# Self attention of a decoder layer: its queries in four quarters of 8 heads instead of two halves of 16

## The chip, the cores and the metric

One Trainium2 chip, all 8 cores. Each core runs the same program on one of the 8 sequences of the batch; nothing is exchanged between cores. The time is device microseconds of the slowest core. The kernel before takes 154.66 us, the median of 3 runs (154.33 to 154.79).

A core has TensorE (PE: matmuls and, through the identity, transposes), VectorE (DVE), ScalarE (ACT), GpSimd (POOL) and SyncE (SP, which only issues the DMAs here). Each runs its own list of instructions in order; semaphores tie the lists together.

## The reference

```python
x = x + self_attention(layernorm(x), Wq, Wk, Wv, Wo)         # the stage that changes
x = x + cross_attention(layernorm(x), context, Wq, Wk, Wv, Wo)
x = x + ffn(layernorm(x), ...)

def self_attention(x, Wq, Wk, Wv, Wo):       # T = 128, E = 512, 32 heads of 16, 8 key heads
    q, k, v = x @ Wq.T, x @ Wk.T, x @ Wv.T
    q = q * cos + rotate_half(q) * sin       # RoPE; likewise k
    scores = q_h @ k_g.T / 4, causal mask    # 4 query heads h share one key head g
    out = softmax(scores) @ v                # per head
    return out @ Wo.T
```

x is 128 x 512 per core and everything is f32. The weights of the cross attention (xk, xv, q0 to q7, o0 to o7) are 512 x 512 chunks of 1 MB.

## The kernel before, in words

The order of the work is written out by hand, one list for each engine.

**Precision.** Most products run on values split into a high part (rounded to fp32r) and a low part (the remainder). For the weights, `hi_w` is made by ACT or POOL from a chunk in `raw`, and `lo_w` by POOL (line 355) or DVE (line 1025). `weight_product` (lines 424, 425, 429) is three matmuls for each tile of 128 rows: hi x hi, hi x lo, lo x hi. A tile of a weight can only be used once its low part is there (`g_wlo`).

**Self attention, up to the scores.** The queries are made in two halves of 16 heads (`self_queries`, line 478: 4 matmuls of 256 columns each in plain f32, which the trace records as 8). Half 0 is rotated by DVE (`rotate`, lines 1076 and 1079, then 1098), half 1 is copied out of its bank by ACT (`rope_a`, line 872) and rotated by POOL (lines 365 to 371). A rotated query of 16 numbers is stacked with itself as (hi, lo, hi, 0) in `q_stack`, 64 numbers for each head (lines 1101, 1103, 869, 894, 378), so that one fp32r product over 64 rows gives the precise score. `turn_query_stacks(k)` transposes 8 heads of the stack at a time, ACT or DVE copies the result to `QTs`. The keys go the same way into `Kbd`, block by block: `keys_turned(n, r)` on ACT and one copy on DVE (line 1107).

**Scores to output.** There are 8 groups j of 4 heads. `self_scores(j)`: the mask goes into a bank (line 510), then the two score matmuls (line 520), in three banks in turn. DVE takes the maximum (line 1115), ACT the four exponentials into `s_p` (line 887, two buffers), DVE the sums (line 1122, group 7 by ACT's accumulator), PE transposes `s_p` (`self_turn`), and ACT (even j) or DVE (odd j) copies that to `s_PT` (six buffers). `self_values(pack)` (line 545) multiplies by the values, in packs of groups (0,1,2,3), (4,5,6) and (7). Then the reciprocals of the sums (lines 1135 and 1137), turned by PE, copied by ACT to `s_recT`, scale the result into `OT_f` (line 1154), which is multiplied by Wo (line 598, the "so" product).

**What fills the gaps.** The keys of the cross attention's context need only the context: `context_keys(n)` for the 4 tiles of xk stand between the groups, behind `self_turn` of groups 4, 6, 7 and at the end. Their tiles are split by POOL (tiles 2, 3: both parts; then the low parts of tiles 0, 1, whose high parts ACT makes inside the stage), behind POOL's rotation of half 1 and the low part of the context (`cTl`, line 374). Behind xk POOL splits xv, then the low parts of q0, then it waits for the second layernorm (`deviation(2)`, line 333), and goes on with q1.

Of the kernel before, what the change touches and what calls it, by code (L numbers as in the profile page):

```python
# [36 lines left out]
SCORES = (3, 4, 7)  # L37
ST = 64
# [3 lines left out]
PACKS = ((0, 1, 2, 3), (4, 5, 6), (7,))  # L42
PT_BUFS = 6
# [40 lines left out]
EARLY_POOL_HI = tiles("xk", 2, 3) + tiles("xv")  # L84
EARLY_ACT = [tiles("xk", 0, 1), tiles("q0") + tiles("q1") + tiles("q2"), tiles("o0")]
EARLY_POOL = [tiles("xk", 2, 3) + tiles("xk", 0, 1) + tiles("xv") + tiles("q0"), tiles("q1") + tiles("q2") + tiles("o0", 0, 1),
# [45 lines left out]
def decoder_layer(nc, x_rope, ctx_t, weights, gamma, beta, out):  # L132
    with ExitStack() as stack:
# [57 lines left out]
        s_p = sb("s_p", [2, SG, P])  # L191
# [65 lines left out]
        def turned_copied(j):  # L257

            return (a_sPT, v_sPT)[j % 2], j // 2 + 1
# [62 lines left out]
        def _(gp):  # L322
# [36 lines left out]
            q3, b3 = (t[:, KEYS:].rearrange("p (h d) -> p h d", d=SD) for t in (rope_a[:], rope_b[:]))  # L359
            r3 = q_rot[:, KEYS:].rearrange("p (h d) -> p h d", d=SD)  # L360
            HD = SD // 2
            gp.wait_ge(a_q1, 1)
            for n in range(2):
                sin3 = rope_n[:, 3 * SD + n * HD:3 * SD + (n + 1) * HD].unsqueeze(1).to_broadcast([P, SH // 2, HD])
                gp.tensor_tensor(b3[:, :, n * HD:(n + 1) * HD], q3[:, :, (1 - n) * HD:(2 - n) * HD], sin3,
                                 ALU.mult).then_inc(g_rope, 1)
            gp.wait_ge(g_rope, 2)
            gp.tensor_tensor(q3, q3, rope_n[:, 2 * SD:3 * SD].unsqueeze(1).to_broadcast([P, SH // 2, SD]),
                             ALU.mult).then_inc(g_rope, 1)
            gp.wait_ge(g_rope, 3)  # L370
            gp.tensor_tensor(r3, q3, b3, ALU.add).then_inc(g_qrot, 1)
# [37 lines left out]
        def _(pe):  # L409
# [82 lines left out]
            pe.wait_ge(*loaded("sq"))  # L492
# [9 lines left out]
            turn_query_stacks(1, bank[6])  # L502

            def self_scores(j):
                bk = bank[SCORES[j % 3]]
                if j >= 3:

                    pe.wait_ge(a_sexp, j - 2)
                pe.wait_ge(a_const, 2)
# [14 lines left out]
            def self_turn(j):  # L524
# [24 lines left out]
            for j in range(3):  # L549
                self_scores(j)  # L550

            pe.wait_ge(*loaded("skv"))
            self_keys_values(1, bank[2], pe_sv)

            CTX_KEYS_IN = (4, 6, SKV - 1)
# [10 lines left out]
            for j in range(SKV):  # L567
                if 3 <= j + 2 < SKV:
# [819 lines left out]
```

## Time and profile before

| | |
|---|---|
| median of 3 runs | 154.66 us |
| the profiled execution's own time | 154.56 us |
| its span on the slowest core (core 5) | 152.8 us |
| spans of the other cores | 151.9 to 152.4 us |
| PE busy | 140.2 us (92%) |
| DVE, ACT, POOL busy | 106.4, 110.5, 95.1 us |
| self attention: first query matmul to "so" product | 9.84 to 35.53 us |

1.76 us of the execution's time lie outside the span. The granted clock is 0.99 to 1.00 on every core. Read the slices of PE first: they are at 9 for nearly the whole kernel, except in the first quarter, where they go down to 6.

```profile
PE   7779969969999999999999999999999999899970
```

### The profile page before, as it was taken

The page shows a single profiled execution, that of the slowest core. Times are in us where ns is not written, and L with a number is a line of the kernel's source. Part 1 is how long each engine was busy: PE and PEld are TensorE (multiplying, and loading weights), DVE is VectorE, ACT ScalarE, POOL GpSimd, SP SyncE. Part 2 cuts the span into 40 slices and gives each one's busy share as a digit, 9 for nine tenths or more (in the row PEclk, how much of TensorE's full clock was granted, in tenths as well). Part 3 has the DMA queues.
Part 4 walks back from the last instruction along what each step waited for, and adds up shares of the span by engine and source line. Part 5 has one row for each costly group of instructions (what it writes and reads, how often), then busy time and mean ns, then how long its engine had stood idle before and what let it go on. Part 6 is the DMA issues. An engine that isn't in the chain of part 4 may idle for free.

```text
span 152.8 us, 2384 instructions; the slowest of 8 cores (151.9 to 152.8 us)
## 1 busy us (share of the span) xinstructions
PE 140.2 (92%) x798; PEld 115.7 (76%) x798; DVE 106.4 (70%) x200; ACT 110.5 (72%) x267; POOL 95.1 (62%) x92
## 2 busy tenths in 40 slices
PE   7779969969999999999999999999999999899970
PEld 5559746637688888888888888888888877779960
DVE  2436859663531394799899878697788996896434
ACT  4117799559974469889999898998999852688200
POOL 7200997999699939634366662546626964799401
PEclk9999999999999999999999999999999999999997
DMA  5999999994006289997395794956929991000002
GB/s 147 189 361 343 335 328 294 174 283 172 0 4 193 84 264 232 287 350 245 92 281 178 247 251 116 285 204 179 288 62 309 268 281 62 6 0 0 0 0 69
DMA packets 5051, 28.50 MB, mean 187 GB/s; under 512 B 560, under 2 KB 816, under 8 KB 2096
## 3 DMA queue, kind: packets, MB, share of 16 engines
q1 hardware_dynamic: 5040, 28.36, 63.3%
q8 instruction: 6, 0.10, 0.2%
q14 instruction: 5, 0.04, 0.1%
HBM read 28.10 MB, written 0.26 MB: 186 GB/s over the span
## 4 chain that ended last, share of the span: by engine, by line
PE 74%; ACT 9%; DVE 7%; DMA 5%; issue 1%; SPq 1%; DVEq 0%; ACTq 0%
PE bank L424 14%; PE bank L429 14%; PE bank L425 14%; PE bank L413 6%; DMA raw<-w_sq_dram 5%; ACT s_p L887 4%; PE bank L677 4%; PE bank L687 3%; PE bank L663 2%; PE bank L662 2%; PE bank L598 2%; PE bank L666 2%; PE bank L683 2%; PE bank L684 2%; PE bank L545 2%
## 5 line engine op out<-in xcount | busy, mean ns | idle before, releaser
L355 POOL TENSOR_TENSOR lo_w<-raw,hi_w 128x512 fp32r<-128x512 f32 (+1 forms) x61 | 80.1, 1336 | 33.2 <-DVE lo_w L1025 22.9
L824 ACT ACTIVATE hi_w<-raw 128x512 fp32r<-128x512 f32 (+1 forms) x86 | 48.4, 638 | 0.0
L1025 DVE TENSOR_TENSOR lo_w<-raw,hi_w 128x512 fp32r<-128x512 f32 x31 | 23.5, 792 | 0.0
L424 PE MATMUL bank<-hi_w,xTh 128*128 128x512 f32 (+1 forms) x52 | 21.0, 405 | 0.2 <-ACT xTh L824 0.2
L425 PE MATMUL bank<-lo_w,xTh 128*128 128x512 f32 (+1 forms) x52 | 19.9, 384 | 0.0
L429 PE MATMUL bank<-hi_w,xTl 128*128 128x512 f32 (+1 forms) x52 | 18.3, 385 | 0.0
L958 ACT ACTIVATE x_p<-bank,x_nb 128x256 f32<-128x256 f32 x32 | 14.8, 475 | 2.8 <-DVE x_nb L1194 2.7
L1194 DVE TENSOR_REDUCE x_nb<-bank 128x2 f32<-128x512 f32 x16 | 11.0, 690 | 6.2 <-PE bank L666 6.1
L1025 DVE TENSOR_TENSOR PTl<-bank,PTh 128x512 fp32r<-128x512 f32 x16 | 10.7, 687 | 4.5 <-ACT PTh L824 4.4
L424 PE MATMUL bank<-hi_w,OTh 128*128 128x512 f32 (+1 forms) x36 | 13.7, 387 | 0.0
L425 PE MATMUL bank<-lo_w,OTh 128*128 128x512 f32 (+1 forms) x36 | 13.1, 370 | 0.0
L1212 DVE TENSOR_TENSOR x_p<-x_p,x_rec 128x512 f32<-128x512 f32 x16 | 12.4, 777 | 0.6
L429 PE MATMUL bank<-hi_w,OTl 128*128 128x512 f32 (+1 forms) x36 | 11.5, 373 | 0.0
L887 ACT ACTIVATE s_p<-bank,s_nb 128x128 f32<-128x128 f32 x32 | 9.6, 400 | 2.5 <-DVE s_sum L1122 1.6
L824 ACT ACTIVATE PTh<-bank 128x512 fp32r<-128x512 f32 x16 | 9.3, 608 | 2.7 <-PE bank L677 2.7
L429 PEld LDWEIGHTS bank<-hi_w,xTl 128*128 128x128 f32 x52 | 9.6, 188 | 2.1
L424 PEld LDWEIGHTS bank<-hi_w,xTh 128*128 128x128 f32 x52 | 9.8, 188 | 1.7 <-ACT xTh L824 0.4
L425 PEld LDWEIGHTS bank<-lo_w,xTh 128*128 128x128 f32 x52 | 9.8, 189 | 1.3
L677 PEld LDWEIGHTS bank<-ident,x_p 128*128 128x128 f32 x64 | 7.7, 140 | 2.4 <-DVE x_p L1212 0.7
L677 PE MATMUL bank<-ident,x_p 128*128 128x128 f32 x64 | 9.4, 275 | 0.0
L663 PE MATMUL bank<-KTl,QTh 128*128 128x256 f32 x32 | 9.0, 282 | 0.0
L662 PE MATMUL bank<-KTh,QTh 128*128 128x256 f32 x32 | 9.0, 281 | 0.0
(165 smaller groups left out, 307.3 us busy)
## 6 DMA issues: line engine op xcount, KB each, us to landing
raw<-w_q_dram SPq DMA_DIRECT2D x8, 1024.0 KB, 11.2
raw<-w_o_dram SPq DMA_DIRECT2D x8, 1024.0 KB, 9.4
raw<-w_up_dram SPq DMA_DIRECT2D x2, 1024.0 KB, 7.7
raw<-w_dn_dram SPq DMA_DIRECT2D x2, 1024.0 KB, 8.5
raw<-w_sq_dram SPq DMA_DIRECT2D x2, 512.0 KB, 8.6
raw<-w_xk_dram SPq DMA_DIRECT2D x1, 1024.0 KB, 12.0
raw<-w_xv_dram SPq DMA_DIRECT2D x1, 1024.0 KB, 13.8
raw<-w_so_dram SPq DMA_DIRECT2D x1, 1024.0 KB, 16.4
```

What stands on the lines that cost most here:

```text
L355: gp.tensor_tensor(lo_w[s][:, tile(c, t)], raw[s][:, tile(c, t)], f32(hi_w[s][:, tile(c, t)]), ALU.subtract).then_inc(g_wlo, 1)
L424: pe.matmul(dst, l, hi_w[s][:, cols], start=start and n == 0, stop=False)
L425: pe.matmul(dst, l, lo_w[s][:, cols], start=False, stop=False)
L429: op = pe.matmul(dst, l, hi_w[s][:, first:first + width], start=False, stop=stop and n == len(firsts) - 1)
L662: pe.matmul(dst, QTh[:, 2 * p + h, :], KTh[:, g, :], start=True, stop=False)
L663: pe.matmul(dst, QTh[:, 2 * p + h, :], KTl[:, g, :], start=False, stop=False)
L677: op = pe.transpose(bank[4 + p][:, (2 * c + h) * P:(2 * c + h + 1) * P], x_p[:, k % 4, h, c * P:(c + 1) * P], ident[:])
L824: return act.activation(dst, src, ACT.Copy, scale=scale)
L887: op = act.activation(s_p[:, j % 2, c, :], bank[SCORES[j % 3]][:, c * P:(c + 1) * P], ACT.Exp, bias=s_nb[:, h:h + 1], scale=1.0, accum_out ...
L958: op = act.activation(x_p[:, k % 4, h, :], bank[2 + p][:, h * KEYS:(h + 1) * KEYS], ACT.Exp, bias=x_nb[:, k % 4, h:h + 1], scale=1.0, accu ...
L1025: return dve.tensor_tensor(dst, src, f32(hi_part), ALU.subtract)
L1212: dve.tensor_tensor(x_p[:, k % 4, :, :], x_p[:, k % 4, :, :], x_rec[:, k % 4, :].unsqueeze(2).to_broadcast([P, 2, KEYS]), ALU.mult).then_i ...
```

## The change

The queries are made in four quarters of 8 heads (128 columns, 4 matmuls each, banks 3, 7, 5 and 0). Each is multiplied, rotated, stacked and turned by itself. Quarters 0 and 1 are rotated by DVE, 2 and 3 by POOL (ACT copies them out of the banks). PE does quarter 0, the key stacks, quarter 1, the turn of stack 0, both score groups 0 and 1, then quarter 2, the turn of stack 1, quarter 3, and goes on with group 2. The mask matmul has a function of its own. `s_p` gets four buffers, `s_PT` five. The packs are (0,1,2,3), (4,5), (6,7); DVE copies the turned groups 1, 3, 5, ACT the others. One more copy of the keys goes from ACT to DVE. The context's products stand behind `self_turn` of groups 3, 5, 6 and at the end. The high parts of xk's tiles 0 and 1 move from ACT to POOL.

```diff
-PACKS = ((0, 1, 2, 3), (4, 5, 6), (7,))
-PT_BUFS = 6
+Q_BANKS = (3, 7, 5, 0)
+PACKS = ((0, 1, 2, 3), (4, 5), (6, 7))
+PT_BUFS = 5
+DVE_TURNED = (1, 3, 5)
-EARLY_POOL_HI = tiles("xk", 2, 3) + tiles("xv")
-EARLY_ACT = [tiles("xk", 0, 1), tiles("q0") + tiles("q1") + tiles("q2"), tiles("o0")]
+EARLY_POOL_HI = tiles("xk", *CTX_KC) + tiles("xv")
+EARLY_ACT = [tiles("q0") + tiles("q1") + tiles("q2"), tiles("o0")]
-        s_p = sb("s_p", [2, SG, P])
+        s_p = sb("s_p", [4, SG, P])
...
POOL:
-            gp.wait_ge(a_q1, 1)
...
+            for part in (2, 3):
+                cols, heads = quarter(part)
+                q3, b3, r3 = (t[:, cols].rearrange("p (h d) -> p h d", d=SD) for t in (rope_a[:], rope_b[:], q_rot[:]))
+                gp.wait_ge(a_q1, part - 1)
+                for n in range(2):
...
+                    gp.tensor_tensor(b3[:, :, n * HD:(n + 1) * HD], q3[:, :, (1 - n) * HD:(2 - n) * HD], sin3,
+                                     ALU.mult).then_inc(g_rope, 1)
+                gp.wait_ge(g_rope, 3 * part - 4)
+                gp.tensor_tensor(q3, q3, rope_n[:, 2 * SD:3 * SD].unsqueeze(1).to_broadcast([P, SH // 4, SD]),
                                  ALU.mult).then_inc(g_rope, 1)
+                gp.wait_ge(g_rope, 3 * part - 3)
+                gp.tensor_tensor(r3, q3, b3, ALU.add).then_inc(g_qrot, 1)
+                gp.wait_ge(a_qst, part + 1)
+                gp.tensor_tensor(stack4[:, heads, 1, :], r3, f32(stack4[:, heads, 0, :]),
+                                 ALU.subtract).then_inc(g_qst, 1)
             gp.wait_ge(a_ctx, 1)
             gp.tensor_tensor(cTl[:], cT[:], f32(cTh[:]), ALU.subtract).then_inc(g_ctx, 1)
...
PE:
-            CTX_KEYS_IN = (4, 6, SKV - 1)
+            CTX_KEYS_IN = (3, 5, 6)
...
             for j in range(SKV):
                 if 3 <= j + 2 < SKV:
+                    self_mask(j + 2)
                     self_scores(j + 2)
+                if j == PACKS[1][-1] + 2:
+                    self_values(1)
                 self_turn(j)
+                if j == 0:
+                    pe.wait_ge(*loaded("skv"))
+                    self_keys_values(1, bank[2], pe_sv)
...
ACT:
             def self_probs(j):
                 act.wait_ge(v_smax, j + 1)
-                if j >= 2:
-                    act.wait_ge(pe_sPT, j - 1)
-                    act.wait_ge(v_ssum, j - 1)
+                if j >= 4:
+                    act.wait_ge(pe_sPT, j - 3)
+                    act.wait_ge(v_ssum, j - 3)
...
             self_probs(0)
-            act.wait_ge(g_qrot, 1)
-            copy(stack4[:, SH // 2:, 0:3:2, :],
-                 q_rot3[:, SH // 2:, :].unsqueeze(2).to_broadcast([P, SH // 2, 2, SD])).then_inc(a_qst, 1)
+            to_rotate(2)
             for j in range(SKV):
                 if j + 1 < SKV:
                     self_probs(j + 1)
                 if j == 0:
+                    to_rotate(3)
+                if j < 2:
+                    stacked(j + 2)
...
-                weights_hi(EARLY_ACT[0][j - 2:j - 1] if j in (2, 3) else [])
...
DVE:
+            queries_stacked(0)
             dve.wait_ge(g_zero, 2)
+            keys_turned(0, 1, 1)
+            queries_stacked(1)
...
             self_max(0)
             self_max(1)
+            dve.wait_ge(pe_qst, 2)
+            dve.tensor_copy(QTs[:, KC:2 * KC, :], four(bank[6])).then_inc(v_QTs, 1)
+            keys_turned(1, 0, 2)
```

`queries_stacked(part)` on DVE is the wait for the quarter's product, `rotate` over 128 columns, the addition, the cast to `q_stack` and the low part. `to_rotate(part)` on ACT copies a quarter to `rope_a`, `stacked(part)` on ACT writes the high parts of a stack.

What stands on PE from the first query product to the first scores. Before (`raw_53` holds sq, `raw_50` skv):

```order
L478 MATMUL bank<-raw_53,xT_f 128x256 x4
L413 MATMUL bank<-ident,k_stack 128x128 x8
L478 MATMUL bank<-raw_53,xT_f 128x256 x4
L413 MATMUL bank<-ident,q_stack 128x128 x8
L510 MATMUL bank<-mask_r,ident_r 128x512
L520 MATMUL bank<-Kbd,QTs 128x256 x2
```

and after (line 488 is `self_queries`, 423 the transposes, 520 the mask, 529 the scores):

```order
L488 MATMUL bank<-raw_53,xT_f 128x128 x4
L423 MATMUL bank<-ident,k_stack 128x128 x8
L488 MATMUL bank<-raw_53,xT_f 128x128 x4
L423 MATMUL bank<-ident,q_stack 128x128 x4
L520 MATMUL bank<-mask_r,ident_r 128x512 x2
L529 MATMUL bank<-Kbd,QTs 128x256 x4
L488 MATMUL bank<-raw_53,xT_f 128x128 x4
L423 MATMUL bank<-ident,q_stack 128x128 x4
L488 MATMUL bank<-raw_53,xT_f 128x128 x4
```

The first scores now stand behind two quarters and one stack; the other two quarters stand behind the scores of two groups.

POOL from the rotation to the first tile of xk. Before (`raw_56` holds xk):

```order
L365 TENSOR_TENSOR rope_b<-rope_a,rope_n 128x16x8 [waits a_q1]
L365 TENSOR_TENSOR rope_b<-rope_a,rope_n 128x16x8
L368 TENSOR_TENSOR rope_a<-rope_a,rope_n 128x256 [waits g_rope]
L371 TENSOR_TENSOR q_rot<-rope_a,rope_b 128x256 [waits g_rope]
L374 TENSOR_TENSOR cTl<-cT,cTh 128x512 [waits a_ctx]
L378 TENSOR_TENSOR q_stack<-q_rot,q_stack 128x16x16 [waits a_qst]
L353 CAST hi_w_57<-raw_56 128x512 [waits ld_w2]
L355 TENSOR_TENSOR lo_w_55<-raw_56,hi_w_57 128x512 [waits g_whi]
```

and after:

```order
L375 TENSOR_TENSOR rope_b<-rope_a,rope_n 128x8x8 [waits a_q1]
L375 TENSOR_TENSOR rope_b<-rope_a,rope_n 128x8x8
L378 TENSOR_TENSOR rope_a<-rope_a,rope_n 128x128 [waits g_rope]
L381 TENSOR_TENSOR q_rot<-rope_a,rope_b 128x128 [waits g_rope]
L383 TENSOR_TENSOR q_stack<-q_rot,q_stack 128x8x16 [waits a_qst]
L375 TENSOR_TENSOR rope_b<-rope_a,rope_n 128x8x8 [waits a_q1]
L375 TENSOR_TENSOR rope_b<-rope_a,rope_n 128x8x8
L378 TENSOR_TENSOR rope_a<-rope_a,rope_n 128x128 [waits g_rope]
L381 TENSOR_TENSOR q_rot<-rope_a,rope_b 128x128 [waits g_rope]
L383 TENSOR_TENSOR q_stack<-q_rot,q_stack 128x8x16 [waits a_qst]
L387 TENSOR_TENSOR cTl<-cT,cTh 128x512 [waits a_ctx]
L361 CAST hi_w_57<-raw_56 128x512 [waits ld_w2]
```

Five instructions became ten, the wait for ACT's stack (`a_qst`) now stands in the middle, ahead of the second rotation and of `cTl`.

PE around the first context product. Before:

```order
L413 MATMUL bank<-ident,s_p 128x128 x4
L545 MATMUL bank<-s_PT,Vs 32x512 x4
L424 MATMUL bank<-hi_w_57,cTh 128x512
L425 MATMUL bank<-lo_w_55,cTh 128x512
L429 MATMUL bank<-hi_w_57,cTl 128x512
L510 MATMUL bank<-mask_r,ident_r 128x512
L520 MATMUL bank<-Kbd,QTs 128x256 x2
```

and after (434, 435, 439 are `weight_product`, 555 the values):

```order
L434 MATMUL bank<-hi_w_57,cTh 128x512
L435 MATMUL bank<-lo_w_55,cTh 128x512
L439 MATMUL bank<-hi_w_57,cTl 128x512
L520 MATMUL bank<-mask_r,ident_r 128x512
L529 MATMUL bank<-Kbd,QTs 128x256 x2
L423 MATMUL bank<-ident,s_p 128x128 x4
L555 MATMUL bank<-s_PT,Vs 32x512 x4
L520 MATMUL bank<-mask_r,ident_r 128x512
L529 MATMUL bank<-Kbd,QTs 128x256 x2
```

The first context product moved up by one group: the scores of the last two groups (6 and 7) now both stand behind it, where before only those of group 7 did.

## Rows read from the trace of the kernel before

**Rows 1.** Busy time by stretch: PE, PEld, DVE, ACT, POOL, granted clock, DMA share, GB/s
```profile
39.30:51.00 11.70, 11.40 (x58) 9.13 (x57) 4.51 (x11) 7.98 (x16) 10.31 (x11) 1.00 0.30 90
51.00:117.00 66.00, 66.00 (x370) 56.13 (x370) 54.63 (x95) 59.23 (x144) 37.12 (x30) 1.00 0.75 217
```

**Rows 2.** The chain that ended last: start us, length us, what
```profile
9.84 1.99 PE bank L478 x8
...
15.62 0.52 PE bank L520 x2
```

**Rows 3.** Timeline of PE: start us, length us, instruction, idle before and releaser
```profile
14.28 1.04 PE L413 MATMUL bank<-ident,q_stack 128*128 128x128 f32 x8
...
16.91 1.05 PE L469 MATMUL bank<-raw,xT_f 128*128 128x128 f32 x8
...
22.06 0.51 PE L520 MATMUL bank<-Kbd,QTs 128*128 128x256 f32 x2 [1.09 <-ACT QTs L824]
...
27.30 0.50 PE L424 MATMUL bank<-hi_w,cTh 128*128 128x512 f32 x1
...
33.72 1.06 PE L545 MATMUL bank<-s_PT,Vs 128*32 128x512 f32 x8
...
35.53 3.68 PE L598 MATMUL bank<-raw,OT_f 128*128 128x256 f32 x16
...
41.37 0.48 PE L424 MATMUL bank<-hi_w,cTh 128*128 128x512 f32 x1
...
45.94 0.48 PE L424 MATMUL bank<-hi_w,xTh 128*128 128x512 f32 x1
```

**Rows 4.** Timeline of DVE
```profile
8.00 0.29 DVE L1076 TENSOR_TENSOR rope_ka<-bank,rope_n 128x128 f32<-128x128 f32 x1 [1.11 <-PE bank L469]
...
8.59 0.29 DVE L1086 TENSOR_TENSOR k_rot<-rope_ka,rope_kb 128x128 f32<-128x128 f32 x1
...
13.52 0.42 DVE L1025 TENSOR_TENSOR q_stack<-q_rot,q_stack 128x256 fp32r<-128x256 f32 x1
...
28.77 0.69 DVE L1115 TENSOR_REDUCE s_nb<-bank 128x4 f32<-128x512 f32 x1 [1.31 <-PE bank L520]
...
31.78 0.35 DVE L1135 RECIPROCAL s_rec<-s_sum 128x32 f32<-128x32 f32 x1 [0.54 <-ACT s_p L887]
...
34.95 0.76 DVE L1154 TENSOR_TENSOR OT_f<-bank,s_recT 128x256 f32<-128x256 f32 x2 [1.27 <-PE bank L545]
```

**Rows 5.** Timeline of ACT
```profile
2.02 0.31 ACT L824 ACTIVATE ident_r<-ident 128x128 fp32r<-128x128 f32 x1
...
16.89 1.14 ACT L887 ACTIVATE s_p<-bank,s_nb 128x128 f32<-128x128 f32 x4 [0.81 <-DVE s_nb L1115]
...
30.17 0.37 ACT L887 ACTIVATE s_p<-bank,s_nb 128x128 f32<-128x128 f32 x1 [1.45 <-DVE s_sum L1122]
...
33.83 0.60 ACT L824 ACTIVATE s_recT<-bank 128x512 f32<-128x512 f32 x1 [1.66 <-PE bank L413]
...
46.72 0.68 ACT L824 ACTIVATE kn<-bank,rstd 128x512 f32<-128x512 f32 x1
```

**Rows 6.** Timeline of POOL
```profile
15.16 0.86 POOL L365 TENSOR_TENSOR rope_b<-rope_a,rope_n 128x128 f32<-128x128 f32 x2 [7.87 <-ACT rope_a L824]
16.10 0.74 POOL L368 TENSOR_TENSOR rope_a<-rope_a,rope_n 128x256 f32<-128x256 f32 x1
...
17.60 1.27 POOL L374 TENSOR_TENSOR cTl<-cT,cTh 128x512 fp32r<-128x512 f32 x1
...
19.52 0.60 POOL L353 CAST hi_w<-raw 128x512 fp32r<-128x512 f32 x1
20.20 1.28 POOL L355 TENSOR_TENSOR lo_w<-raw,hi_w 128x512 fp32r<-128x512 f32 x1
...
33.62 6.41 POOL L355 TENSOR_TENSOR lo_w<-raw,hi_w 128x512 fp32r<-128x512 f32 x5
...
41.90 0.23 POOL L383 TENSOR_SCALAR q_scale<-rstd 128x1 f32<-128x1 f32 x1
```

More of the change, by code:

```diff
@@ L257, in turned_copied, with quarter @@
         def turned_copied(j):
-            return (a_sPT, v_sPT)[j % 2], j // 2 + 1
+            by_dve = len([i for i in DVE_TURNED if i <= j])
+            return (v_sPT, by_dve) if j in DVE_TURNED else (a_sPT, j + 1 - by_dve)
+        def quarter(part):
+            return slice(part * P, (part + 1) * P), slice(part * SH // 4, (part + 1) * SH // 4)
         def slot(c):
@@ L547, in self_values @@
                 op.then_inc(pe_spv, 1)
[L549 to L553, printed above, removed]
-            CTX_KEYS_IN = (4, 6, SKV - 1)
+            self_mask(0)
+            self_mask(1)
+            self_scores(0)
+            self_scores(1)
+            pe.wait_ge(*loaded("sq"))
+            self_queries(2)
+            pe.wait_ge(a_qst, 2)
+            pe.wait_ge(v_qst, 2)
+            turn_query_stacks(1, bank[6])
+            pe.wait_ge(a_QTs, 1)
+            self_queries(3)
+            self_mask(2)
+            self_scores(2)
+            CTX_KEYS_IN = (3, 5, 6)
             def context_keys(n):
@@ L910, in _ @@
                         act.wait_ge(pe_spv, 1)
-                    copy(s_PT[:, j % PT_BUFS, :], bank[6][:]).then_inc(a_sPT, 1)
-                if j == 1:
-                    act.wait_ge(pe_qst, 3)
-                    copy(QTs[:, 2 * KC:3 * KC, :], four(bank[1])).then_inc(a_QTs, 1)
-                weights_hi(EARLY_ACT[0][j - 2:j - 1] if j in (2, 3) else [])
+                    copy(s_PT[:, j % PT_BUFS, :], bank[6 - j % 2][:]).then_inc(a_sPT, 1)
+                if j == 2:
+                    act.wait_ge(pe_qst, 4)
+                    copy(QTs[:, 3 * KC:, :], four(bank[1])).then_inc(a_QTs, 1)
             act.wait_ge(pe_srec, 1)
             copy(s_recT[:], bank[1][:]).then_inc(a_srec, 1)
-            weights_hi(EARLY_ACT[1])
+            weights_hi(EARLY_ACT[0])
             act.wait_ge(pe_k, 1)
@@ L926, in _ @@
             copy(Vh[:, 0, :], bank[4][:]).then_inc(a_v, 1)
-            weights_hi(EARLY_ACT[2])
+            weights_hi(EARLY_ACT[1])
             def queries(u):
@@ L1139, in _ @@
                                         [P, SG, SKV, SD])).then_inc(v_srec, 1)
-                if j % 2:
+                if j == 1:
+                    dve.wait_ge(pe_qst, 3)
+                    dve.tensor_copy(QTs[:, 2 * KC:3 * KC, :], four(bank[1])).then_inc(v_QTs, 1)
+                if j in DVE_TURNED:
                     dve.wait_ge(pe_sPT, j + 1)
@@ L1145, in _ @@
                     dve.tensor_copy(s_PT[:, j % PT_BUFS, :], bank[5][:]).then_inc(v_sPT, 1)
-                if j == 2:
-                    dve.wait_ge(pe_qst, 4)
-                    dve.tensor_copy(QTs[:, 3 * KC:, :], four(bank[1])).then_inc(v_QTs, 1)
             dve.wait_ge(a_srec, 1)
```

120 lines of the change are left out of this document (61 added, 59 removed).

## The prediction

> **What bounds the kernel now.** I read three views in this order: busy time by stretch, the chain of waits, then the timeline of each engine. By stretch, PE is full from 51 to 117 us (66.00 of 66.00) and nearly full from 39.3 to 51 (11.40 of 11.70) [rows 1]. So the cross attention is bound by PE itself. A microsecond won ahead of it moves it as a whole, as long as nothing else in it stands at a fixed time. The self attention, from the first query product at 9.84 to the "so" product at 35.53 [rows 2, 3], is not bound by one engine: the chain goes from PE to ACT to DVE and back, and PE waits, for instance 1.09 us at 22.06 for ACT's copy of QTs [rows 3]. What counts here is when each link gets its input. So I carry the new order through it, one engine at a time, with the durations of before. Starts are on the clock of the trace before, since everything up to 9.84 (the landing of sq's first half) stays.
>
> **First scores.** A quarter's product is 4 matmuls of 128 columns. The keys' product has that form and takes 1.05 us [rows 3]; a half took 1.99 [rows 2]. So quarter 0 ends at 10.9. DVE: the keys' rotation and addition are 128 wide, from 8.00 to 8.88 [rows 4], 0.88 us. I add two steps, the cast (I take a start 0.04 behind the end) and the low part (0.27 later, 0.29 long, as the 128 wide addition): 1.48 us. The stack's low part is there at 12.4; before, half 0's ended at 13.94 [rows 4]. PE does the key stacks and quarter 1 till 12.6, turns the stack by 13.2 (8 transposes are 1.04 [rows 3], 4 are 0.6), ACT copies QTs in 0.60 (as any 512 wide copy of it, s_recT for one [rows 5]) by 13.9, and the first scores start at 13.9. Before: 15.62 [rows 2]. **1.7 us earlier.** DVE is busy till then with one block of keys (0.69, as its 512 wide maximum [rows 4]) and quarter 1 (1.48), till 14.4, and takes the maximum from 14.45 to 15.15. ACT comes to the exponentials at 15.35, behind a copy of keys, a stack and cTh. Before: 16.89 [rows 5]. **1.5 us earlier.**
>
> Four quarters cost PE 4 x 1.05 = 4.2 us against 2 x 1.99 = 4.0: 0.2 more, all of it in places where PE waits anyway.
>
> **POOL, which now comes later.** Before, ACT copied the half for POOL ahead of QTs, and POOL started at 15.16 [rows 6]. Now this copy is behind the exponentials of group 0: 15.35 + 1.02 (four exponentials, 1.14 with the tail of the last [rows 5]) + 0.31 (a 128 wide copy by ACT [rows 5]) = 16.7. POOL's work doubles in count. Prices for forms that the trace does not show: the 64 wide product lies between 0.23 us (q_scale, 128x1) and 0.45 (the 128 wide products: a start 0.41 behind the other, 0.86 both [rows 6]); I take 0.30. The 128 wide ones lie between 0.37 (half of 0.74) and 0.74 (the 256 wide one, if narrowing brought nothing [rows 6]); I take 0.45, the row of that width. So, with 0.08 for each wait: quarter 2 is rotated at 16.76 + 0.58 + 0.08 + 0.45 + 0.08 + 0.45 = 18.4. ACT stacks it (0.42) by 18.9, POOL's low part ends at 19.4, quarter 3 is rotated at 21.0, ACT stacks it by 21.45, the low part ends at 21.96. cTl (1.27), cast and low part of xk's first tile (19.52 to 21.48 before, 1.96 together [rows 6]) end at **25.1 instead of 21.5: 3.6 us later.** Before, the first context product ran at 27.30 [rows 3] and did not wait for it. Now it stands one group earlier, and I expect PE to be there at 23.6.
>
> The Trainium skill's page "VectorE: DVE Perf Modes", section on the TRN2 errata, says that SBUF-source instructions of VectorE and ScalarE pay a fixed cost each, so that many small ones lose. It speaks against quarters. The trace agrees for DVE: 0.29 at 128 columns and 0.42 at 256 [rows 4], so 0.16 is fixed, and DVE's six added instructions of quarter 1 carry 0.9 us of it. In the sum this has no place of its own, as it is already in the 1.48.
>
> **Middle of the stage.** PE does quarter 2 (from 14.45), the turn of stack 1, quarter 3 and group 2 by 17.4, turns group 0, makes the values' product and scores of group 3 (19.0 to 19.35), turns group 1 and stack 2. DVE then takes sum, QTs and s_PT one behind the other, so that QTs for group 4 is there at 21.28 and scores(4) start at 21.3, before 22.06 [rows 3]: **0.75 earlier.** Turn 2, stack 3, scores(5), turn 3 end at 23.6. Here PE waits for xk's low part till 25.15: 1.5 us, a new wait. Behind it on PE stand the scores of groups 6 and 7. The three context matmuls take 0.75 (0.50 is one with its tail [rows 3], the step between them half of it), scores(6) and turn 4 0.9, values of pack 0 1.06 (33.72, 8 records of the same kind [rows 3]), and scores(7) end at 28.4. Its maximum starts at 28.43, before 28.77 [rows 4]. **Only 0.35 is left of the gain.**
>
> **End of the stage.** Before, the last exponentials waited, with two s_p buffers, for the sum of group 5, and started 1.45 us idle at 30.17 [rows 5], 1.4 behind the start of the last maximum. Now, with four, they wait for the maximum alone: 28.43 + 0.69 + 0.03 = 29.15, **1.0 earlier**; they last 1.52, as before (31.69, and the reciprocal at 31.78 right behind [rows 4]), and end at 30.67. DVE's own row (sum 5, copy 5, sum 6, 0.6 each) ends at 30.9, so the reciprocal starts at 31.0 instead of 31.78. It and s_rep take 1.3, the turn 0.7, ACT's s_recT 0.60 [rows 5]: 33.65. Before it was 34.43, but DVE's last copy of s_PT, behind s_rep, held up PE's last values, and OT_f started at 34.95 [rows 4]. Now ACT copies group 7 at 31.75, and the last values are done at 33.3. OT_f starts at 33.7, **1.25 earlier**. The "so" product came at 35.53 [rows 3], right behind the last context product; now that is done at 33.7, and OT_f's first half (0.42) lets it start at 34.15. **1.38 us earlier, the sum.**
>
> **From there on** all is as before and PE bound, so 1.38 should stay. I looked for what stands at a fixed time. POOL does some 3.5 us later what follows xk. xv's last tile and the four of q0 were split in one go from 33.62 to 40.03 [rows 6], so xv's last was done at 34.9 and is now at 38.4; PE wants it at 41.37 - 1.4 = 40.0 [rows 3]. q0's last comes at 43.5, and its first, at 39.7, is wanted at 45.94 - 1.4 = 44.5 [rows 3]. rstd and q_scale, before done at 42.1 [rows 6], have to wait for q0 now: rstd is there at 44.05, wanted by ACT at 46.72 - 1.4 = 45.3 [rows 5]. The smallest cover is this last, 1.3 us; if it were gone, ACT's second copy of kn would hold up PE's turn of it by what is missing. ACT has 12 copies of q0 to q2 behind s_recT and reaches xTh 0.2 us late, with 0.8 of PE work before its use.
>
> The sum is made against the profiled execution: 154.56 - 1.38 = 153.2 us. That execution is 0.1 below the median of the runs (154.66), so 153.2 to 153.3 is forecast; I say 153.2.
>
> For POOL's prices the page "GPSIMD Engine Reference", section 3.1, gives 4497 ns for a tensor_tensor of 2048 f32, an estimate of 0.28 us for 128 columns if it all scaled. By it the six 128 wide ones would save 1.0 us, and the time would be that of rival B. The trace has 0.45 for that width [rows 6], and the row decides.
>
> **Rivals.**
> - **A, as worked out:** PE waits about 1.5 us for xk's low part, and the stage ends 1.4 earlier. 153.2 us; 50%. Its own range is 152.7 to 153.8.
> - **B, POOL is early enough.** With POOL's lower prices (6 x 0.08 and 4 x 0.07 = 0.8 less) xk is there at 24.3, and PE's wait is halved; each 0.1 us of it goes straight into scores(7). 152.4 us. For it: the second 128 wide product starts ahead of the end of the first, 0.86 for both. Against: of the ten only two have no wait ahead of them. 14%.
> - **C, slower: POOL's small instructions cost what the wide ones do.** 6 x 0.29 + 4 x 0.15 = 2.3 us more, xk at 27.4, and PE's wait in front of the first context product grows to 3.8 us. It decides from 26.5 on (25.1 + 1.4). Time 154.56 - 1.38 + 2.3 = 155.5. For it: a chain of ten on POOL, with ACT in the middle, is now in the path of two score groups. Against: the 128 wide rows at 0.45. 9%.
> - **D, the gain does not come through.** The stage ends earlier, but ACT's 12 copies, POOL's late rstd or the second copy of kn hold up PE between 35 and 51, or DVE's 0.9 us more of small work shifts the first half by as much: 154.4 us, 13%.
> - **E, in between:** waits that I put too short (two or three hops of ACT and DVE in the middle, 0.2 us each): 153.9, 14%. That the change does not do what it says is excluded by the order.
>
> **Numbers.** A measurement of this kernel tells 0.3% (0.46 us) from no change. Faster: A, B, most of E, 76%. Within 0.3%: D, 14%. Slower: C and a little, 10%. The range takes A with its own range, B and E, and reaches halfway to D and C: 152.3 to 154.6.
>
> **What would show it.** First scores at 13.9, first exponentials at 15.35, POOL's rotation starting at 16.7. The first context product waits for POOL's low part, 1 to 2 us; its start is at 25.1. The last exponentials start 0.7 us behind the last maximum, not 1.4. OT_f at 33.7, "so" at 34.15, and the same 117 us behind it. I am wrong if PE finds xk ready, if POOL's 128 wide instructions are not near 0.45, or if "so" starts 1.4 earlier and the span does not follow.

## The result: 3.1 us slower

The kernel after takes 157.77 us, the median of 4 runs (157.52 to 158.91), against 154.64 (154.33 to 154.79) for the kernel before. The ratio is 1.022, with a 95% interval of 1.017 to 1.027. I had forecast 153.2 with a range of 152.3 to 154.6: wrong in sign.

| | before | after |
|---|---|---|
| the profiled execution's own time | 154.56 us | 157.65 us |
| span of the slowest core | 152.8 (core 5) | 154.8 (core 1) |
| spans of the other cores | 151.9 to 152.4 | 152.9 to 154.0 |
| time outside the slowest span | 1.76 | 2.85 |
| first query product to "so" product, slowest core | 25.69 | 25.69 |
| "so" product to the first turn of q_nat | 14.40 | 15.9 on six cores, 17.5 on cores 1 and 3 |
| from there to the end, slowest core | 102.8 | 102.4 |
| PE, POOL busy | 140.2, 95.1 | 142.5, 97.0 |

Of the 3.09 us between the two executions, 3.1 are in the second layernorm ("so" product to q_nat, on core 1), 1.1 lie outside the span, and 1.1 come back: the first query product is 0.7 earlier (9.13 instead of 9.84, the landing of its weights, which is chance: it lies between 8.4 and 9.8 over the cores of the two) and the end 0.4 shorter. The other executions of the kernel after have 2.0 to 3.2 us outside the slowest span. The stage that was to be 1.38 shorter is as long as before.

One thing is needed to read the experiments: in all executions of e1 and e4, three of four of e5, two of four of e13 and single ones of others, cores of one die or of both ran at a lower clock throughout, so only the cores or executions without it are given.

### The profile page after: what moved, and what is told of

Read it like the earlier page. It is cut to its first block, busy times and chain, and to the rows that moved or that the text cites. A ratio compares the mean times of both kernels' runs of the same rounds, so it can differ in the third digit from the quotient of the medians.

```text
span 154.8 us, 2434 instructions; the slowest of 8 cores (152.9 to 154.8 us)
## 1 busy us (share of the span) xinstructions
PE 142.5 (92%) x814; PEld 117.6 (76%) x814; DVE 109.3 (71%) x206; ACT 109.8 (71%) x268; POOL 97.0 (63%) x99
## 4 chain that ended last, share of the span: by engine, by line
PE 72%; DVE 12%; DMA 5%; POOL 5%; ACT 2%; issue 2%; SPq 1%; DVEq 0%
PE bank L434 15%; PE bank L439 14%; PE bank L435 14%; PE bank L423 5%; DMA raw<-w_sq_dram 5%; PE bank L701 4%; PE bank L711 3%; PE bank L686 2%; PE bank L687 2%; PE bank L707 2%; PE bank L690 2%; PE bank L622 2%; PE bank L708 2%; DVE xn L1093 2%; PE bank L555 1%
## 5 line engine op out<-in xcount | busy, mean ns | idle before, releaser
L848 ACT ACTIVATE hi_w<-raw 128x512 fp32r<-128x512 f32 (+1 forms) x84 | 47.2, 639 | 0.0
L435 PE MATMUL bank<-lo_w,xTh 128*128 128x512 f32 (+1 forms) x52 | 20.4, 394 | 0.0
```

The costliest lines, as they stand in the source:

```text
L435: pe.matmul(dst, l, lo_w[s][:, cols], start=False, stop=False)
L848: return act.activation(dst, src, ACT.Copy, scale=scale)
```

## The profile after

The page of after, PE's busy tenths and its granted clock:

```profile
PE   7799976989599999999999999999999999899970
PEclk9999999999959999999999999999999999999996
```

There are two new dips: a 5 in the eleventh slice (38.7 to 42.6 us), where PE waits, and a 5 in the clock one slice later.

PE's timeline, from the first query product to the second layernorm (start, length, instruction, idle before and releaser). It answers [rows 3].

```profile
9.13 1.16 PE L488 MATMUL bank<-raw,xT_f 128*128 128x128 f32 x8
...
13.21 0.74 PE L529 MATMUL bank<-Kbd,QTs 128*128 128x256 f32 x4 [0.22 <-ACT QTs L848]
...
24.59 0.47 PE L434 MATMUL bank<-hi_w,cTh 128*128 128x512 f32 x1 [1.64 <-POOL lo_w L363]
...
30.29 1.05 PE L555 MATMUL bank<-s_PT,Vs 128*32 128x512 f32 x4
31.27 0.66 PE L423 MATMUL bank<-ident,s_p 128*128 128x128 f32 x4
32.45 0.66 PE L423 MATMUL bank<-ident,s_rep 128*128 128x128 f32 x4 [0.52 <-DVE s_rep L1184]
33.03 1.05 PE L555 MATMUL bank<-s_PT,Vs 128*32 128x512 f32 x4
...
34.82 3.65 PE L622 MATMUL bank<-raw,OT_f 128*128 128x256 f32 x16
...
40.71 0.44 PE L423 MATMUL bank<-ident,xn 128*128 128x128 f32 x2 [0.87 <-DVE xn L1093]
41.98 0.44 PE L423 MATMUL bank<-ident,xn 128*128 128x128 f32 x2 [0.83 <-DVE xn L1093]
...
43.12 0.63 PE L435 MATMUL bank<-lo_w,cTh 128*128 128x512 f32 x1
```

Add 0.71 to stand on the clock of before. Up to 24.59 every step is where the prediction had it, within 0.3. The two packs of two groups (L555) take 1.05 us each, as much as the eight records of before, 1.06 [rows 3]. Behind the two waits for xn, a matmul of 128x512 takes 0.63 instead of 0.40: that is the lower of the two clock levels, 1.2 GHz.

DVE, and POOL beside it:

```profile
28.13 0.69 DVE L1159 TENSOR_REDUCE s_nb<-bank 128x4 f32<-128x512 f32 x1 [0.81 <-PE bank L529]
...
30.64 0.35 DVE L1182 RECIPROCAL s_rec<-s_sum 128x32 f32<-128x32 f32 x1
31.07 1.32 DVE L1184 COPY s_rep<-s_rec 128x512 f32<-128x512 f32 x1
34.20 0.76 DVE L1201 TENSOR_TENSOR OT_f<-bank,s_recT 128x256 f32<-128x256 f32 x2 [1.81 <-PE bank L555]
...
38.50 0.42 DVE L1209 TENSOR_TENSOR x_in<-x_in,bank 128x256 f32<-128x256 f32 x1 [0.84 <-PE bank L622]
38.96 0.43 DVE L1211 BATCH_NORM_STATS2 stats<-x_in 128x6 f32<-128x256 f32 x1
...
39.75 2.18 DVE L1093 TENSOR_SCALAR xn<-x_in,mv 128x256 f32<-128x256 f32 x2
```

```profile
16.04 0.60 POOL L375 TENSOR_TENSOR rope_b<-rope_a,rope_n 128x64 f32<-128x64 f32 x2 [8.54 <-ACT rope_a L848]
16.72 0.46 POOL L378 TENSOR_TENSOR rope_a<-rope_a,rope_n 128x128 f32<-128x128 f32 x1
...
30.84 1.27 POOL L363 TENSOR_TENSOR lo_w<-raw,hi_w 128x512 fp32r<-128x512 f32 x1
...
36.75 6.31 POOL L363 TENSOR_TENSOR lo_w<-raw,hi_w 128x512 fp32r<-128x512 f32 x5
43.03 0.55 POOL L341 TENSOR_TENSOR rstd<-var_eps,half 128x1 f32<-128x1 f32 x1
```

The same two places on DVE in the trace of before, and PE's wait for xn in it:

```profile
32.21 0.87 DVE L1137 COPY s_rep<-s_rec 128x512 f32<-128x512 f32 x1
...
40.50 0.61 DVE L1055 TENSOR_SCALAR xn<-x_in,mv 128x256 f32<-128x256 f32 x2
```

```profile
40.91 0.70 PE L413 MATMUL bank<-ident,xn 128*128 128x128 f32 x4 [0.30 <-DVE xn L1055]
```

The centring of x (two instructions on xn) takes 2.18 us; before it took 0.61, with POOL idle beside it since 40.03 [rows 6]. Now POOL is in a row of five low parts. POOL's five end a fifth of the row apart, the third and fourth at 40.53 and 41.79; PE gets the two halves at 40.71 and 41.98, 0.2 behind each. s_rep, also from SBUF to SBUF, takes 1.32 and ends 0.28 behind POOL's 32.11. Not every instruction that reads SBUF is held up: the addition at 38.50, which reads PSUM and SBUF, takes its usual 0.42 beside the same row of low parts, and the statistics behind it, which read x_in from SBUF, their usual 0.43.

**Outside the span.** The views end with the last instruction, the trace's DMA records don't. In after, on cores 1, 3 and 7, a 16 KB packet on the instruction queue begins 1.7 to 2.2 us behind the core's last instruction. Before has none on any core. On core 1 it ends, by the record of the packets, at 157.89, 0.24 us past the execution's time of 157.65.

## Experiments on the centring

Ratios are to the kernel before, whose median was 154.59 to 154.74 in every batch. The same names stand for the same kernels throughout (e1, e2, ...).

**e2: before, with POOL made late.** Nothing else of the change.

```diff
-... tiles("xv") + tiles("q0"), tiles("q1") + tiles("q2") + ...
+... tiles("xv") + tiles("q0") + tiles("q1", 0, 1), tiles("q1", 2, 3) + tiles("q2") + ...
```

> The kernel before, with two more weight tiles (q1, 0 and 1) split by POOL ahead of the second rstd, so that POOL is busy from 40.0 to 42.6 us, when DVE centres x at 40.5. Nothing else of the change is in it. Port theory: the centring pair takes 2.0 to 2.2 us instead of 0.61, PE waits up to 1.5 us more for xn, and some cores show the lower clock behind it: 154.6 becomes 156.1 to 157.8 us. Rival (the late POOL alone, through rstd): rstd comes 2.5 us later but ACT has cover, so the time stays at 154.6 and the pair at 0.61.

Measured: 157.75 us, ratio 1.018 (1.011 to 1.025). DVE and POOL in it:

```profile
40.35 2.18 DVE L1055 TENSOR_SCALAR xn<-x_in,mv 128x256 f32<-128x256 f32 x2
```

```profile
33.48 8.90 POOL L355 TENSOR_TENSOR lo_w<-raw,hi_w 128x512 fp32r<-128x512 f32 x7
```

The pair takes 2.18 to 2.20 on all cores. Four cores also lost clock, with spans of 155.0 to 155.7; the others have 152.9 to 153.9. "So" to q_nat takes 15.95 or 17.55, and from there to the end 102.8 as before, so the later rstd costs nothing. POOL's lateness alone, without a quarter in sight, costs as much as the whole change. That the two totals agree is chance: here 2.9 are in the slowest span and nothing outside it, in the change 2.0 and 1.1.

**e1: after, with q0's low parts behind rstd.**

```diff
-EARLY_POOL = [... + tiles("xv") + tiles("q0"), tiles("q1") + ...
+EARLY_POOL = [... + tiles("xv"), tiles("q0") + tiles("q1") + ...
```

> The changed kernel, with the low parts of q0 moved behind the second layernorm's rstd on POOL, so that POOL has nothing running when DVE centres x. Port theory (DVE's centring and POOL's weight split cannot use SBUF at the same time; in the changed kernel the two centring instructions took 2.18 us instead of 0.61 and each ended about 0.28 behind the end of a POOL instruction): the pair is back at 0.61 us, PE's waits of 0.87 and 0.83 us for xn go back to the 0.3 of before, no core shows a granted clock under full speed between 34 and 54 us, and the time falls from 157.8 to 154.5-155.5 us. Rival (the centring is slow for another reason, such as the scores' banks, DVE's own row or the DMA traffic): the pair stays at 2.2 us and the time at 157.8. Second rival (the late q0 holds up PE instead): the pair is at 0.61 but PE waits for lo_w from 46 on.

Measured on cores 0 to 3: xn 0.61 or 0.62, "so" to q_nat 14.35, as before. But POOL now has 14 low parts or more in a row behind rstd (20 on cores 0 and 3), and DVE meets them at the probabilities. Core 3:

```profile
39.92 0.62 DVE L1093 TENSOR_SCALAR xn<-x_in,mv 128x256 f32<-128x256 f32 x2
...
54.90 1.06 DVE L1259 TENSOR_TENSOR x_p<-x_p,x_rec 128x512 f32<-128x512 f32 x1
...
56.07 1.57 DVE L1259 TENSOR_TENSOR x_p<-x_p,x_rec 128x512 f32<-128x512 f32 x1
```

Each takes 0.69 before. On cores 1 and 2 the first took 4.73 and 4.77. Core 1, DVE and POOL:

```profile
55.10 4.73 DVE L1259 TENSOR_TENSOR x_p<-x_p,x_rec 128x512 f32<-128x512 f32 x1
```

```profile
41.80 17.48 POOL L363 TENSOR_TENSOR lo_w<-raw,hi_w 128x512 fp32r<-128x512 f32 x14
```

POOL's row ends at 59.28, x_p at 59.83: there DVE got its turn only when POOL had nothing left, four instructions of POOL later. On core 2 it is the same (59.57 and 60.12). The wait at the centring is gone and a new one is there: the spans are 154.0 to 157.7.

**e5: after, with three unused matmuls ahead of each wait for xn.**

```diff
 for n in range(2):
+    if ln == 2:
+        warm_up(3, bank[7], mask_r[:])
     pe.wait_ge(v_xn, 2 * ln - 1 + n)
```

> The changed kernel with three unused matmuls ahead of each of PE's two waits for the centred x (six in all, their result is never read). It takes the clock apart from the wait. If the fall of the granted clock on some cores is caused by PE's idle time around the centring, all cores keep full speed between 34 and 54 us, the centring still takes 2.2 us, cores 1 and 3 lose the extra 1.55 us that they had over the others, and the slowest core falls by 1 to 1.5 us: about 156.3-156.8 us. If the clock falls for another reason, it stays at 0.89 in that stretch on some cores and the time stays at 157.8.

Measured: 156.77 us (one execution), xn still 2.23, "so" to q_nat 15.95 on all eight cores, and the clock 1.00 on all of them between 34 and 54 us. The slowest span is 153.9 instead of 154.8. So the wait is worth 1.55 us on every core, and the clock behind it another 1.5 on the cores that it hits, which set the time.

**e7: after, each centring cut into 255 columns and 1.**

```diff
-dve.tensor_scalar(xn[:, cols], ...)
+dve.tensor_scalar(xn[:, first:first + KEYS - 1], ...)
+dve.tensor_scalar(xn[:, first + KEYS - 1:first + KEYS], ...)
```

 Port theory: each piece is slower by itself (0.42 us for 255 columns, about 0.1 for one) but does not wait for POOL: the four end 1.0 to 1.2 us after the first starts instead of 2.18, PE's waits for xn fall by 1 us, and the time falls to 155.5-156.8. Rival (any DVE instruction that reads SBUF waits for POOL here): the four take 2.2 us or more, up to one POOL instruction of 1.26 us each, and the time stays at 157.8 or rises.

```profile
40.24 0.93 DVE L1094 TENSOR_SCALAR xn<-x_in,mv 128x255 f32<-128x255 f32 x1
41.09 0.20 DVE L1096 TENSOR_SCALAR xn<-x_in,mv 128x1 f32<-128x1 f32 x1
41.21 1.23 DVE L1094 TENSOR_SCALAR xn<-x_in,mv 128x255 f32<-128x255 f32 x1
```

Measured: 157.81, ratio 1.021 (1.019 to 1.023). The four pieces take 2.31 to 2.34 us together. An odd width is held up as well, so my remedy fell. The rival of this run, that every DVE instruction which reads SBUF waits, does not follow: the statistics above do not. That it is POOL's row which holds up the pair stands by e1 and e2.

## Experiments on the stage

**e3: after, with the context's products one group later.**

```diff
-CTX_KEYS_IN = (3, 5, 6)
+CTX_KEYS_IN = (4, 5, 6)
```

> The changed kernel with nothing but the first context product one group later (behind the turns of groups 4, 5, 6). Theory: PE's new wait for xk's low part (1.64 us) goes and the stage from the first query product to the so product falls from 25.69 to 24.8 us, as in the version with q0 moved; but POOL still splits q0 when DVE centres x, so the pair of centring instructions takes 1.3 to 2.3 us, depending on where POOL's 1.26 us instructions stand, and some cores lose clock: 156.0 to 157.5 us, still slower than before (154.7). Rival (the wait of 1.64 us is the cause of the slowdown): 154 us or less.

Measured: 156.26, ratio 1.011 (1.009 to 1.014). The stage takes 24.4 to 24.7 instead of 25.69, s_rep 0.79. The gain in the stage is real, about 1.2 us, once the first context product doesn't stand ahead of the scores of group 6 while POOL is late. The centring still takes 2.07 to 2.12.

**e4: e1 and e3 together.**

> As the first one (q0 behind the rstd), and the first context product one group later, behind the turn of group 4 instead of 3. It tells whether PE's wait for xk's low part (1.64 us in the changed kernel) costs the end of the stage. Theory: the wait falls to under 0.4, scores of group 6 start at about 23.2 us instead of 25.6, and the stage, from the first query product to the so product 25.69 us in both kernels, gets 0.5 to 1.0 us shorter; time 0.5 to 1.0 below the first one. Rival: ACT's row of exponentials and copies bounds the stage, the wait only changes its place, and the stage stays within 0.3 us of 25.7.

Measured on cores 0 to 4: stage 24.4 to 24.8, xn 0.61, and x_p 1.06 and 1.57, or 4.74. Spans 152.1 to 156.0. The two cures add, and POOL's backlog takes them back.

**e6: POOL's work balanced by ACT's.** The high parts of xk's tiles 0 and 1 go back to ACT, POOL takes one tile of q0 ahead of rstd and leaves q2's tiles 2 and 3 and all of o0 for behind the first probabilities; context products late.

> The changed kernel with POOL's work placed so that it is idle when DVE needs the shared SBUF port: ACT makes the high parts of xk's tiles 0 and 1 again, only the first tile of q0 stands ahead of the second rstd, and q2's tiles 2, 3 and o0's 0, 1 stand behind the first normalised probabilities; first context product behind group 4. Theory: stage 24.8 us, the centring pair 0.61 us, the first two normalising instructions 0.69 us each, no clock lost: 1.0 to 1.8 us below the kernel before, 153.0 to 153.7 us, that is what was forecast for the change itself. Rival (the rest behind the stage has its own limit, such as POOL's backlog reaching q2 or o0): PE waits between 58 and 66 us and the time is 154.5 or more.

Measured: 156.25, ratio 1.011 (1.008 to 1.014): the rival came true. Stage 24.45, xn 0.61, the first two x_p 0.69; but q_nat to the end takes 104.8 instead of 102.8, and 2.3 to 3.4 us lie outside the span:

```profile
65.69 0.66 PE L702 MATMUL bank<-ident,x_p 128*128 128x128 f32 x4 [0.35 <-DVE x_p L1261]
70.27 0.74 PE L712 MATMUL bank<-PTl,Vh 128*128 128x512 f32 x2 [1.19 <-DVE PTl L1065]
```

POOL has ten low parts in a row there, and PE, bound by itself before, waits for a DVE that shares with it.

**e8: e7 and e3 with POOL's lists shifted.**

> The odd widths of the centring, the first context product behind group 4, and POOL's q2 tiles 2, 3 and o0 behind the first normalised probabilities; q0 stays ahead of the rstd on POOL. Theory: stage 24.8 us, centring 1.0 to 1.2 us instead of 2.2, normalising instructions at 0.69: 153.8 to 154.8 us, level with or a little below the kernel before. Rival: rstd, which is late, now holds up ACT's second copy of kn (its cover was 1.3 us and the stage is shorter by 0.9), PE waits for kn at about 47 us, 155 or more.

Measured: 158.67, ratio 1.027 (1.024 to 1.031): stage 24.45, xn near 2.2 in all, q_nat to the end 105.0. It tells nothing that e6 and e7 don't.

**e9: POOL's work evened out over ACT and DVE.** Context products late (4, 5, 6). ACT makes the high parts of xk's tiles 0 and 1 and of xv's tiles 2 and 3, DVE the low parts of o0's tiles 2 and 3.

```diff
-EARLY_POOL_HI = tiles("xk", *CTX_KC) + tiles("xv")
+EARLY_POOL_HI = tiles("xk", 2, 3) + tiles("xv", 0, 1)
-EARLY_POOL = [... + tiles("q0"), tiles("q1") + tiles("q2") + tiles("o0", 0, 1), tiles("o0", 2, 3)]
+EARLY_POOL = [... + tiles("q0", 0, 1), tiles("q0", 2, 3) + tiles("q1") + tiles("q2"), tiles("o0", 0, 1)]
-DVE_STEP = [[[], []], ...
+DVE_STEP = [[[], tiles("o0", 2, 3)], ...
```

> The change with the context's products one group later (groups 4, 5, 6), and with POOL's work evened out: ACT makes the high parts of xk's tiles 0 and 1 and of xv's tiles 2 and 3, POOL splits q0's tiles 0 and 1 before rstd, all of q0's rest, q1 and q2 behind it, o0's tiles 0 and 1 behind the first probabilities, and DVE takes o0's tiles 2 and 3 behind its second low part of queries. Theory (the loss is DVE waiting for POOL at the centring, and a backlog of POOL only moves the wait): POOL is done ahead of the centring near 38.6, the pair takes 0.61, first query product to so is 24.5, so to q_nat 14.35, and as POOL comes to the cross attention with no more than before, q_nat to the end stays 102.8: slowest span about 151.9, time 153.3 to 154.0. Rival (any gain ahead of the cross attention is given back in it): q_nat to the end is 104 or more again, time 155 to 156.

Measured: 154.97 (10 runs), ratio 1.005 (1.002 to 1.008). Slowest span 152.4, q_nat to the end 103.8. DVE's two new pieces, beside POOL's, end where the next maximum should long have run:

```profile
58.57 3.29 DVE L1066 TENSOR_TENSOR lo_w<-raw,hi_w 128x512 fp32r<-128x512 f32 x2
61.79 0.68 DVE L1244 TENSOR_REDUCE x_nb<-bank 128x2 f32<-128x512 f32 x1
```

And the time is 2.1 to 2.9 above the slowest span. My expectation, 153.3 to 154.0, missed by these two.

**e11: e9 with the context's products where the change put them (3, 5, 6).**

> As the kernel with POOL's work evened out, but with the context's products where the change put them (groups 3, 5, 6). It holds the change's order whole and cures only POOL's lateness. Theory (the stage itself gains nothing in this order, since the product of the context waits for POOL's first low part, and the late last exponentials, s_rep and the pack of two groups take the rest): first query product to so 25.5 to 25.7 as before and as after, centring 0.61, time 154.4 to 154.9, level with before. Rival (the stage's gain was also lost to POOL's lateness): so comes 24.5 behind the first query product, time 153.5.

Measured: 156.24, ratio 1.010 (1.007 to 1.013), stage 25.3 on six cores, s_rep 0.64. (Core 3, whose granted clock was 0.72 between 9 and 15 us, took 26.9.) The stage came 0.2 under my figure, the time above it: 2.2 to 3.2 us lie outside the span, and q_nat to the end takes 103.7 to 103.9 as in e9.

**e10: e9 with the packs of before.** One group in the last pack instead of two.

> As the kernel with POOL's work evened out and the context's products late, with the packs of before, (0,1,2,3), (4,5,6), (7): only one group's product is left behind the last copy of s_PT instead of two. My prediction took 0.55 us for the last pack of two groups, where 1.05 was measured. Theory (the two groups in different column groups of the array cost as much as four): the last pack takes about 0.55 and so comes 0.4 to 0.5 earlier against the first query product, 24.0 to 24.1. Rival (the last pack of one group costs 1.05 as well, or DVE and ACT are what so waits for): so comes at 24.5, nothing gained.

```profile
30.13 1.66 PE L556 MATMUL bank<-s_PT,Vs 128*32 128x512 f32 x6
...
33.07 1.05 PE L556 MATMUL bank<-s_PT,Vs 128*32 128x512 f32 x2 [0.25 <-ACT s_PT L849]
```

Measured: 155.97, ratio 1.008 (1.005 to 1.011), stage 25.05, 0.6 later than e9. The rival was right, and the time is worse than it said: a pack costs 1.05 us with one group, two or four, where its groups start together. The pack of three takes 1.66 because its third group starts 0.6 behind the other two.

## Experiments outside the span

PE has 16 more records after (the page's x814 instead of x798), as many more weight loads, and 5 more waits in its list: 37 more instructions. (A matmul in plain f32 counts as two records.)

**e13: after, PE leaves out each wait for a count it has already waited for.** In e14 and e15 too.

```diff
+def wait_once(semaphore, value):
+    if waited.get(id(semaphore), 0) < value:
+        waited[id(semaphore)] = value
+        pe.wait_ge(semaphore, value)
```

> The kernel after, where PE leaves out each wait for a count that it has already waited for on the same semaphore (76 instructions fewer, order and results unchanged). Theory: time outside the span back to 1.8 us, spans as in after (slowest 154.8 to 155.4), time 156.7 to 157.1, so 1 us of the 3.1. Rival (PE's list does not matter): 157.8 as after, outside 2.5 to 2.9.

Measured: 156.82 and 157.02 us in two executions; the time outside is 1.82 in both, the slowest spans 155.0 and 155.2 as expected. No core has a late packet. This is 0.9 us of the 3.1.

**e12: before, with 40 more instructions at PE's end.**

> The kernel before, with 80 waits on a semaphore that has long been reached appended to PE's list, behind its last matmul (they become 40 instructions; the change adds 37 to what PE gets). PE is done some 4 us ahead of the end, so nothing in the span waits for them. Theory (PE's longer list needs one more block of instructions, which is fetched at the very end, outside the span): the spans stay at 152 to 153, the time outside grows from 1.8 to between 2.1 and 3.4 us, time 155.0 to 156.0. Rival (the time outside has to do with the order or with the other engines' lists): outside 1.8, time 154.6.

Measured: 154.67, ratio 1.001 (0.997 to 1.004), outside 1.75 to 1.87. The rows of the page for the instruction queue, where before has 6:

```profile
q8 instruction: 7, 0.11, 0.3%
```

My expectation missed. The seventh packet is there, but it begins at 147.2 to 148.9 us on the eight cores, inside the span, and costs nothing. So a longer list alone does no harm. That the harm comes where the next block is asked for when the core is just done fits the packets of after, but no run moves that moment alone.

**e15: before, with PE's repeated waits left out.**

> Control: the kernel before, with PE's repeated waits left out (73 instructions fewer on PE). Theory: nothing changes, as PE waits for data and for itself, not for its list: 154.6, outside 1.8. Rival (the waits cost PE time, since a matmul behind them is issued later): spans 0.3 to 1 us shorter, time 153.6 to 154.3, and what the cured kernel gains would be partly theirs.

Measured: 154.67, ratio 1.000 (0.996 to 1.004). The waits are free where no packet is late.

**e14: all causes cured.** e9 with `wait_once`, and the low parts shared out anew: DVE takes three tiles, each in a place of its own, and POOL one less.

```diff
-EARLY_POOL = [..., tiles("q0", 2, 3) + tiles("q1") + tiles("q2"), tiles("o0", 0, 1)]
+EARLY_POOL = [..., tiles("q0", 2, 3) + tiles("q1", 0, 1) + tiles("q2") + tiles("o0", 0), tiles("o0", 1, 2)]
+EARLY_DVE = tiles("q1", 2, 3)          # one behind the low part of Vl, one behind KTl's first
-DVE_STEP = [[[], tiles("o0", 2, 3)], ...
+DVE_STEP = [[[], tiles("o0", 3)], ...
```

> The order of the change with the context's products one group later, POOL's work evened out, PE's repeated waits left out, and DVE's share of the low parts moved: q1's tile 2 behind the low part of the values and tile 3 behind the first low part of KT, o0's tile 3 behind the second low part of queries, where the earlier version had two tiles of o0 there (3.29 us, which held up the maxima and took back 0.9 us). Theory (stage -1.2, nothing given back, nothing outside): slowest span 151.2 to 151.8, outside 1.8, time 153.0 to 153.6, faster than before by 0.7 to 1.0%. Rival (DVE's pieces wait for POOL again, and hold up KT's second low part or the maxima): slowest span 152.4, time 154.2.

Measured: 152.98 us (152.85 to 153.20), ratio 0.989 (0.9875 to 0.991); spans 150.2 to 151.1, outside 1.75 to 1.86.

```profile
39.25 0.62 DVE L1104 TENSOR_SCALAR xn<-x_in,mv 128x256 f32<-128x256 f32 x2
...
54.25 0.69 DVE L1272 TENSOR_TENSOR x_p<-x_p,x_rec 128x512 f32<-128x512 f32 x1
...
58.57 1.58 DVE L1074 TENSOR_TENSOR lo_w<-raw,hi_w 128x512 fp32r<-128x512 f32 x1
60.48 0.69 DVE L1254 TENSOR_REDUCE x_nb<-bank 128x2 f32<-128x512 f32 x1 [0.32 <-PE bank L699]
```

This is the change's order of the queries, 1.1% faster than before. Of the 1.7 us, 1.2 lie in the stage (24.45) and 0.4 behind q_nat (102.4). The kernel before was never run with the same places for the context's products and the low parts, so how much of this is the quarters' own is not shown.

## Why the prediction was wrong

- **First scores, POOL's start, POOL's prices, the wait for xk: as measured.** On the clock of before the first scores came at 13.92 (13.9), the rotation on POOL at 16.75 (16.7), its 64 wide product at 0.30 and the 128 wide ones at 0.46 (0.45), the first context product at 25.30 (25.15), behind a wait of 1.64 (1.5).
- **The end of the stage: three terms missed, some 1.35 of the 1.38 together.** The last maximum came at 28.84, 0.4 late. "It and s_rep take 1.3" was 1.75: s_rep took 1.32, as it waits for POOL's low part. The 1.3 was read from a row that had a shorter wait of this kind in it: before, s_rep took 0.87 and also ended 0.28 behind a low part of POOL's, which ended at 32.80; in e11, where it starts beside a cast of POOL's, it takes 0.64. "The last values are done at 33.3" took 0.55 for a pack of two groups, half of the 1.06 for eight records; measured are 1.05, and no less for one group (e10). The "so" product came at 35.53, where before had it.
- **"From there on all is as before and PE bound, so 1.38 should stay": this step failed.** I went through what POOL would be late with, item by item, and compared each with when its consumer wants it. All of them were in time: PE never waited for xv, q0 or rstd. I did not ask who else is slowed while POOL is still working. POOL's work lay in the gap in which DVE centres x, and the 1.55 us came from there. "As long as nothing else in it stands at a fixed time" looked for fixed times only.
- **The clock was no term at all.** PE idle for 0.87 and 0.83 us in a stretch that had been full brought the lower clock on cores 1 and 3, 1.5 us more, and such cores set the time. e5 takes exactly this away.
- **The part outside the span was held at 1.76.** It was 2.85 (2.0 to 3.2 in the other executions), with late blocks of instructions; without PE's repeated waits there are none, and it is 1.82 (e13).
- **Rival D had the place and not the mechanism:** it named ACT's copies, rstd and kn. The slower rival C bet on POOL's prices, which were as assumed. No rival had two engines sharing something.

The Trainium skill has the rule that I passed over: "SBUF — State Buffer", section "Who interferes with whom", says that a copy, cast or tensor_scalar of VectorE in its two-port mode, and any VectorE instruction with two SBUF inputs beside a GpSimd instruction that reads SBUF, contends with GpSimd for a shared port pair, which one of them holds for a whole instruction. The trace agrees for xn, s_rep and x_p (2.18, 1.32 and 1.06 us beside POOL's low parts, 0.61, 0.64 and 0.69 where none was running when they started), and for the additions with one input from PSUM, which are not held up (0.42).

What stays open: which of the cores lose the clock in a given run, and why x_p gets its turn after one of POOL's low parts on some cores of e1 and only behind the whole row on others (1.06 and 4.77 us).

## What to carry to other kernels

When a change makes an engine late, list not only what waits for its results but also what runs beside its work now that ran beside its idle time before. Between DVE and POOL this was worth a wait for a tensor_scalar and a copy from SBUF to SBUF and for a product of two SBUF inputs, and PE's idle time behind it can cost its clock too. Moving POOL's backlog only moves the wait; it has to be given to engines with idle time, in pieces as long as each gap.

## What the runs showed of the hardware

- DVE's TENSOR_SCALAR from SBUF to SBUF, 0.61 for two of 256 columns, took 2.07 to 2.25 in each kernel whose POOL was in a row of low parts at that time. Cut into 255 columns and 1, the four took 2.18 to 2.34 (e7, e8).
- It goes both ways: beside x_p, two of POOL's low parts took 1.72 us on core 3 of e1 instead of 1.3.
- Matmuls of 32 rows out by 512 columns in plain f32: 1.05 us for one, two or four column groups that start together.
- In eight profiled executions with late instruction packets (after, e3, e5, e6, e7, e9, e10, e11), the last such packet of any core ends 0.24 or 0.25 us past the execution's time. In e8 it is 0.15: there the slowest span and the 1.8 us of the kernels without late packets come out later. In before, e2 and e12 to e15 no packet ends behind the span, and the time is 1.74 to 1.87 above the slowest span. A trace's span can be complete and still not show 1 us of a kernel's time. The Trainium skill's page "Runtime: NRT & Kernel Launch", section "Instruction fetch mechanics", has the list streamed in blocks of 16 KiB and the crossing mostly hidden. The packets have that size; hidden they are in e12, and not where the block is asked for at the very end.
